# One edge record per unit, transposed attributes and a vector bias in a two-layer graph network

### What does this kernel compute?

```python
h = relu(layernorm(x))
# layer 0
act_neighbor = segment_sum((h @ W_neighbor)[src] * edge_weight[:, None], dst)
x = x + h @ W_self + act_neighbor + bias
h = relu(layernorm(x))
# layer 1 (h0, h1: parts of h)
r = silu(edge_attr_16 @ M1); r = silu(r @ M2); r = silu(r @ M3)
tpw = (r @ M4).reshape(-1, 4, 64)
m0e, m1e = products of tpw, (h0 @ W_up0)[src], (h1 @ W_up1)[src], edge_attr_4
msg0, msg1 = segment_sum(m0e, dst), segment_sum(m1e, dst)
x = x + normalized(update(msg0, msg1, h0, h1))
```

### What does the change do?

The host pads the edge arrays to a whole number of units, packs source, target and weight of a unit into one record of 24 words to a partition, and lays the attributes out transposed. The kernel's tail tables and their loads go. The queue of loads fetches the record of unit i + 3 in iteration i, when unit i's one-hot matrices are made and its gathers have landed; the attribute and tile loads of iteration i stand behind it in the queue, as they stood behind the three loads before. TensorE no longer transposes attributes, VectorE no longer copies them, and the bias is added to the tile's `x` by VectorE in place of a matmul with a matrix of ones.

```diff
-    tails = ((src_tail, src), (dst_tail, dst), (w_tail, weight), (a4_tail, attr4), (a16_tail, attr16))
...
-                        sp.wait_ge(s_tail, 16 * len(tails))
-                        for tab, of in tails:
...
-                act.wait_ge(s_zw, 1)
-                for tab, of in tails:
...
-                def load_idx(u, k9, i):
-
-                    for j in range(2):
-                        sp.wait_ge(got1[(i + 1) % 2][j], k9 * (16 * G))
-                    sp.dma_start(idx_1[:, i % 3, :].rearrange("p (j g) -> p j g", g=G), unit_of(src_u, u)).then_inc(idx_in[i % 3], 16)
-
-                def load(u, use, i):
-
-                    s = i % 2
-                    sp.wait_ge(hot1[s], use)
-                    sp.dma_start(dsti_1[:, s, :].rearrange("p (j g) -> p j g", g=G), unit_of(dst_u, u)).then_inc(dst_in[s], 16)
-                    sp.dma_start(wgt[:, s, :].rearrange("p (j g) -> p j g", g=G), unit_of(w_u, u)).then_inc(dst_in[s], 16)
+                def load_rec(u, k9, use, i):
+
+                    if i >= 3:
+                        sp.wait_ge(hot1[(i + 1) % 2], use)
+                        sp.sem_inc(s_turn, 1)
+                        for j in range(2):
+                            sp.wait_ge(got1[(i + 1) % 2][j], k9 * (16 * G))
+                    sp.dma_start(rec_i[:, i % 3, :], row_of(rec, u)).then_inc(rec_in[i % 3], 16)
 
                 def load_attr(w, b, turn):
 
-                    sp.wait_ge(attr_tp, turn - 1)
-                    sp.dma_start(attr[:, b, :].rearrange("p (j n) -> p j n", j=2), unit_of(a16_u, w)).then_inc(attr_in[b], 16)
+                    sp.wait_ge(z1_ready, turn - 1)
+                    sp.dma_start(attr[:, b, :], row_of(attr16, w)).then_inc(attr_in[b], 16)
...
                         for i in range(U):
-                            load_idx(start + (k * U + (i + 1)), k * UP + i // 2, i + 1)
-                            load(start + (k * U + i), pz * R1 + k * UP + i // 2, i)
+                            done = k * UP + i // 2 + 1
+                            load_rec(start + (k * U + (i + 3)), done, pz * R1 + done, i + 3)
                             for m in range(V_SUM[i], V_SUM[i + 1]):
                                 load_attr(k * VU + (m + 3), (m + 3) % 2, pz * NU + k * VU + (m + 3))
...
-                def turn_attr(b, turn, half):
+                def first(b, half, r3_before):
 
                     pe.wait_ge(attr_in[b], half * 16 + 16)
-                    nc.tensor.transpose(ps[:, ZB, 0:P], attr[:, b, :], ident[:, :]).then_inc(attr_tp, 1)
-
-                def first(turn, r3_before):
-
-                    pe.wait_ge(attr_copied, turn + 1)
                     pe.wait_ge(r3_ready, r3_before)
                     for q in range(4):
-                        mm = nc.tensor.matmul(ps[:, ZA, q * P:(q + 1) * P], m1_sb[:, q, :], attr_t, start=True, stop=True)
+                        mm = nc.tensor.matmul(ps[:, ZA, q * P:(q + 1) * P], m1_sb[:, q, :], attr[:, b, :], start=True, stop=True)
                     mm.then_inc(z1_ready, 1)
...
                     pe.wait_ge(tile_ht, turn + 1)
-                    nc.tensor.matmul(tile_ps[0:TR, :], ones[:, 0:TR], bias_sb[:, :], start=True, stop=False)
                     for b in range(2):
-                        mm = nc.tensor.matmul(tile_ps[0:TR, :], hT[:, b * P:b * P + TR], ws_sb[:, b, :], start=False, stop=(b == 1))
+                        mm = nc.tensor.matmul(tile_ps[0:TR, :], hT[:, b * P:b * P + TR], ws_sb[:, b, :], start=(b == 0), stop=(b == 1))
...
-                def copy_attr(turn, z1):
-
-                    dve.wait_ge(attr_tp, turn + 1)
-                    dve.wait_ge(z1_ready, z1)
-                    nc.vector.tensor_copy(attr_t, ps[:, ZB, 0:P]).then_inc(attr_copied, 1)
...
                     nc.vector.tensor_copy(hT.rearrange("p (b n) -> p b n", b=2)[:, :, 0:TR],
                                           tile_ps.rearrange("p (b n) -> p b n", b=2)[:, :, 0:TR]).then_inc(tile_ht, 1)
+                    nc.vector.tensor_tensor(xt_in[0:TR, :], xt_in[0:TR, :], bias_sb[0:TR, :], ALU.add).then_inc(tile_xb, 1)
```

More of the change, by code:

```diff
@@ L84, in bc, with build @@
     return ap.to_broadcast(shape)
-def build(nc, x, src, dst, attr16, attr4, weight, w_self, w_nb, bias, w_up0, w_up1, m1, m2, m3, m4,
+def build(nc, x, src, dst, attr16, attr4, weight, rec, w_self, w_nb, bias, w_up0, w_up1, m1, m2, m3, m4,
           w_lin0, w_lin1, w_sc0, w_sc1, wc0, wc1, w_b0, w_b1, gamma0, beta0, gamma1, out):
@@ L95, in build, with units @@
     r_tab = nc.dram_tensor("r_tab", [NU, P, 4 * P], F32).ap()
[L96 to L100, removed]
-    tails = ((src_tail, src), (dst_tail, dst), (w_tail, weight), (a4_tail, attr4), (a16_tail, attr16))
-    E0 = (NU - 1) * 2 * SC
[L105 to L114, removed]
+    def units(full):
+        if len(full.shape) == 1:
+            return full.rearrange("(u j p g) -> u p j g", j=2, p=P, g=G)
+        return full.rearrange("(u j p g) f -> u p j (g f)", j=2, p=P, g=G)
+    E0 = (NU - 1) * 2 * SC
+    src_u, dst_u, a4_u = units(src), units(dst), units(attr4)
     def unit_of(view, u):
-        if isinstance(u, int) and u == NU - 1:
-            return view[1]
-        return view[0][ds(u, 1), :, :, :].rearrange("o p j g -> (o p) j g")
+        return view[ds(u, 1), :, :, :].rearrange("o p j g -> (o p) j g")
     def row(ap):
@@ L185, in build @@
         s_wts2 = sem("s_wts2")
-        s_tail = sem("s_tail")
         s_chk_in = sem("s_chk_in")
@@ L210, in build @@
         zeros = acc[:, 0, 0:(NPAD - N) * D // P]
-        wts = [(ws_sb[:, :, :], w_self.rearrange("(k p) n -> p k n", p=P)), (bias_sb[0:1, :], bias.unsqueeze(0))]
+        wts = [(ws_sb[:, :, :], w_self.rearrange("(k p) n -> p k n", p=P)), (bias_sb[:, :], bias.unsqueeze(0).to_broadcast([P, D]))]
         for g in range(8):
@@ L292, in _ @@
                 sp.wait_ge(s_hst, 32 * NCH)
-                sp.wait_ge(s_tail, 32 * len(tails))
             @block.gpsimd
@@ L345, in _ @@
                 dve.sem_inc(s_zx, 1)
-                for to, value in ((m1_sb[:], 0.0), (m2_sb[:], 0.0), (m3_sb[:], 0.0), (bias_sb[:, :], 0.0), (cst, 0.0), (neg, -1)):
-                    nc.vector.memset(to, value).then_inc(s_v0, 1)
-                count[0] += 6
+                for to in (m1_sb[:], m2_sb[:], m3_sb[:]):
+                    nc.vector.memset(to, 0.0).then_inc(s_v0, 1)
+                count[0] += 3
                 step(nc.vector.memset(eps_sb[:, :], EPS))
@@ L482, in build @@
         xt_in, ht_in, hT = (flat23[:, 11784 + k * D:11784 + (k + 1) * D] for k in range(3))
-        attr_t = flat23[:, 12552:12680]
         r1 = mlp[:, 0:512]
@@ L497, in build @@
         rel_1 = edge_sb[:, 864:872]
-        idx_1 = edge_sb[:, 872:896].bitcast(I32).rearrange("p (s k) -> p s k", s=3)
-        dsti_1 = edge_sb[:, 896:912].bitcast(I32).rearrange("p (s k) -> p s k", s=2)
-        wgt = edge_sb[:, 912:928].rearrange("p (s k) -> p s k", s=2)
+        rec_1 = edge_sb[:, 1120:1192].rearrange("p (s k) -> p s k", s=3)
+        rec_i = rec_1.bitcast(I32)
         cols = edge_sb[:, 928:1088].rearrange("p (a c) -> p a c", a=5)
@@ L517, in edge_sem @@
             return done_sems[-1]
-        idx_in = [edge_sem(f"idx_in{n}") for n in range(3)]
-        dst_in = [edge_sem(f"dst_in{s}") for s in range(2)]
+        rec_in = [edge_sem(f"rec_in{n}") for n in range(3)]
         got1 = [[edge_sem(f"got1_{s}{j}") for j in range(2)] for s in range(2)]
@@ L530, in build @@
         attr_in = [edge_sem(f"attr_in{b}") for b in range(2)]
-        attr_tp, attr_copied, z1_ready, r1_ready, z2_ready, r2_ready, z3_ready, r3_ready = (
-            edge_sem(n) for n in ("attr_tp", "attr_copied", "z1_ready", "r1_ready", "z2_ready", "r2_ready", "z3_ready", "r3_ready"))
+        z1_ready, r1_ready, z2_ready, r2_ready, z3_ready, r3_ready = (
+            edge_sem(n) for n in ("z1_ready", "r1_ready", "z2_ready", "r2_ready", "z3_ready", "r3_ready"))
         r3_stored = [edge_sem(f"r3_stored{b}") for b in range(2)]
-        tile_in, tile_tp, tile_ht, tile_self, tile_x1, x1_stored = (
-            edge_sem(n) for n in ("tile_in", "tile_tp", "tile_ht", "tile_self", "tile_x1", "x1_stored"))
+        tile_in, tile_tp, tile_ht, tile_self, tile_xb, tile_x1, x1_stored = (
+            edge_sem(n) for n in ("tile_in", "tile_tp", "tile_ht", "tile_self", "tile_xb", "tile_x1", "x1_stored"))
         group_in, group_step, group_f, group_tp, group_cols = (
@@ L551, in edges_of @@
             return tab[ds(g * GE, GE)].rearrange("(c e) -> c e", e=P)
-        IDX_USES = [(2 * R1 - n + 2) // 3 for n in range(3)]
+        REC_USES = [(2 * R1 - n + 2) // 3 for n in range(3)]
         with nc.Block() as block:
@@ L593, in _ @@
                     start = sp.value_load(start_i[0:1, 0:1], min_val=0, max_val=OFF)
-                    sp.dma_start(idx_1[:, 0, :].rearrange("p (j g) -> p j g", g=G), unit_of(src_u, start)).then_inc(idx_in[0], 16)
+                    for i in range(3):
```

(92 more changed lines are left out.)

7 lines of the change are left out of this document (removed).

### What does the profiler show before the change?

How to read it: one execution, slowest core, us unless ns; L and a number is a source line. 1 busy time by engine, 2 the same in 40 slices (tenths; PEclk the granted TensorE clock), 3 DMA queues, 4 the chain that set the end, 5 groups by cost and what they waited for, 6 DMA issues and landing times. The chain is left out here.

```text
span 4094.2 us, 88515 instructions
## 1 busy us (share of the span) xinstructions
PE 3707.7 (91%) x23398; PEld 2857.7 (70%) x23398; DVE 2875.4 (70%) x7520; ACT 2035.3 (50%) x6662; POOL 2868.0 (70%) x3000
## 2 busy tenths in 40 slices
PE   3999999999999999987999999999999999999974
PEld 2787787878788787875666666666666666666654
DVE  6656556565756656456888888888888888888866
ACT  4434434343434434255555555555565565555532
POOL 5777777777777777707777777777777777777702
PEclk9999999999999999999999999999999999999987
DMA  6655556565655556575444444444444444444423
GB/s 208 172 147 160 155 153 168 141 171 142 173 152 157 162 146 174 146 236 148 132 133 134 133 133 132 133 133 134 132 133 132 133 135 133 132 132 133 132 81 114
DMA packets 633403, 596.45 MB, mean 146 GB/s; under 512 B 414102, under 2 KB 485927, under 8 KB 632376
## 3 DMA queue, kind: packets, MB, share of 16 engines
q0 software_dynamic: 142384, 386.86, 33.5%
q1 hardware_dynamic: 453156, 146.30, 14.5%
q10 hardware_dynamic: 37576, 59.98, 4.3%
HBM read 500.61 MB, written 92.25 MB: 145 GB/s over the span
## 5 line engine op out<-in xcount | busy, mean ns | idle before, releaser
L1191 POOL DMA_INDIRECT work<-up_tab,work x1616 | 1539.5, 953 | 496.7 <-issue 451.7
L1474 ACT ACTIVATE work<-work 128x64 f32<-128x64 f32 x4848 | 1201.4, 334 | 835.4 <-DMA work<-up_tab,work 835.4
L628 POOL DMA_INDIRECT acc<-h_tab,edge_sb x1328 | 1255.4, 945 | 457.1 <-issue 425.8
L1502 PE MATMUL ps<-mlp,work 128*128 128x128 f32 x3232 | 763.4, 318 | 151.5 <-DVE work L1547 141.0
L1502 PEld LDWEIGHTS ps<-mlp,work 128*128 128x128 f32 x3232 | 491.5, 192 | 480.4 <-issue 290.8
L1489 PE MATMUL ps<-m_diag,work 128*128 128x512 f32 x1616 | 802.4, 619 | 10.1 <-DMA work<-r_tab 10.1
L820 PEld LDWEIGHTS ps<-work,acc 128*128 128x128 f32 x5312 | 669.3, 193 | 186.4 <-issue 168.0
L820 PE MATMUL ps<-work,acc 128*128 128x128 f32 x5312 | 681.5, 276 | 10.8 <-DVE work L953 10.8
L1505 PE MATMUL ps<-mlp,work 128*128 128x32 f32 x3232 | 628.5, 277 | 0.0
L1504 PE MATMUL ps<-mlp,work 128*128 128x32 f32 x3232 | 497.2, 236 | 0.0
L1505 PEld LDWEIGHTS ps<-mlp,work 128*128 128x128 f32 x3232 | 492.8, 193 | 0.0
(11 more groups left out here) (241 smaller groups left out, 4076.7 us busy)
## 6 DMA issues: line engine op xcount, KB each, us to landing
r_tab<-acc ACTq DMA_DIRECT2D x202, 256.0 KB
work<-r_tab SPq DMA_DIRECT2D x202, 256.0 KB, 3.0
work<-up_tab,work POOLq DMA_INDIRECT x1616
acc<-h_tab,edge_sb POOLq DMA_INDIRECT x1328
mlp<-in_edge_attr SPq DMA_DIRECT2D x198, 64.0 KB
h_tab<-work SPq DMA_DIRECT2D x10, 640.0 KB, 6.7
work<-x_tab SPq DMA_DIRECT2D x1, 6400.0 KB, 21.2
x_tab<-mlp ACTq DMA_DIRECT2D x50, 125.0 KB
```

What stands on the lines that cost most here:

```text
L628: pool.indirect_dma_start(out=rows_1[:, s, q, :], out_offset=None, in_=h_tab, in_offset=bass.IndirectOffsetOnAxis(ap=idx_1[:, i % 3, q:q + ...
L1191: pool.indirect_dma_start(out=rows_g[:, s, q, :], out_offset=None, in_=table, in_offset=bass.IndirectOffsetOnAxis(ap=idx[:, s, q:q + 1], a ...
L1474: last = nc.scalar.activation(x1s[:, j, v, g, :], rows_g[:, s, q, (v + 1) * C:(v + 2) * C], ACT.Copy, scale=sh[:, s, a:a + 1])
L1502: nc.tensor.matmul(bank[:, 0:4 * W], pair[:, 2, :], hot[:, 1:5, :].rearrange("p a w -> p (a w)"), start=(g == 0), stop=False)
```

### How fast was the old version?

| | before |
|---|---|
| median of 3 runs (lowest to highest) | 4101.23 us (4094.8 to 4106.37) |
| the profiled execution's own time | 4095.95 us |
| its span | 4094.2 us |
| PE (TensorE matmul) busy | 3707.7 us, 91% |
| DVE (VectorE) busy | 2875.4 us, 70% |
| ACT (ScalarE) busy | 2035.3 us, 50% |
| POOL (GpSimd) busy | 2868.0 us, 70% |
| gathers of the first edge loop (POOL) | 1,328, 945 ns mean |
| gathers of the second edge loop (POOL) | 1,616, 953 ns mean |
| packets of DMA queue q1 (plain loads and stores) | 453,156 for 146.30 MB |

### Faster or slower?

The edit hardly moved the run time (-0.39%).

The changed kernel takes 4085.40 us (median of 13 runs, 4080.28 to 4089.67) against 4101.23 us (median of 13 runs, 4091.83 to 4112.21) for the kernel before: a ratio of 0.9961, 95% interval 0.9952 to 0.997. It is 16 us faster; 27 us were forecast.

The account below looks back on a forecast made before the run. The prediction took GpSimd's gather pace to bound the first edge loop, with the second untouched. Savings of 20 + 6 + 1 = 27 us gave 4101 - 27 = 4074 us, 8 times in 10 between 4056 and 4097 us.

Parts of the forecast that it names:

- GpSimd sets the pace: First edge loop: 1,328 gathers, each 1.245 us from start to start, need 1,653 us.
- The 29 us that could be won: First edge loop: of 427.5 us idle before gathers, 398 are regular gaps; only some 29 us are not gather pace.
- these come mostly from TensorE: First edge loop: the 29 us come mostly from TensorE, which frees the gathered rows late.
- 20 of them back: First edge loop: without transposes, copy waits and bias matmuls TensorE gains slack, returning 20 of the 29 us.
- The rival that the prediction named: Load queue waits for gathers, starving TensorE: 2 us in each of 45 tiled units, 4155 us; slower by over 0.3%: 0.10.
- 6 us at the loop's end: End of first edge loop: without late target and weight loads the tile chain ends with the gathers, saving 6 us.
- 1 us at the start: Kernel start: five small loads and their fills go, saving 1 us.

### Why was the prediction right in direction, though its two larger terms failed?

**The main cause.** The gain of 16 us is what the order of the load queue left of a larger one. The record load (one load of source, target and weight for a unit) waits for its unit's one-hot matrices and gathers, and it stands ahead of the attribute and tile loads in a queue that runs in order. Records and padded arrays alone, in the change's load order, took 4127.4 us, 0.6% more than the kernel before; taking the transposes and bias matmuls off TensorE as well brought that to 4085.4 us, a gain of 42 us. Put back one at a time, the bias matmul cost 4.5 us and the transposes 12 us, far less than the 42 us of both; and without the records, with three loads per unit, the lighter TensorE gave no gain at all (4098.9 us). With the same loads in the other order, attributes and tiles first (the good order), the kernel took 4071.0 us, and 4071.6 us with all of the TensorE work back. The price of the order is 56 us with that work and 14 us without (59 and 12 us by the ratios to the kernel before, since the runs stood on different chips).

**GpSimd sets the pace: right.** The prediction held that the loop can't be shorter than its 1,328 gathers at 1.245 us. With the loads in the good order, no gap between two gathers was longer than 0.34 us, and the loop took 1659.1 us with TensorE's extra work and 1660.9 us without it.

**The 29 us that could be won: somewhat too many.** The forecast took 29 us of the loop as not gather pace. The undisturbed loop measures 1,327 steps in 1659.1 us, 1.250 us each, so in the trace of the kernel before, with 1681.95 us, it was 23 us. The rounded 945 ns and 0.30 us made the difference.

**That these come mostly from TensorE: not what the trace says.** Of GpSimd's 26.8 us of waits for TensorE before the change, most are regular gaps of 0.30 us. Of the 23.4 us above that gap, the profile puts 6.4 us (6 gaps) down to TensorE, 1.2 us to a late source load and 15.8 us (24 gaps) to nothing that it shows. With the good load order all of them were gone, with TensorE's work as much as without it.

**20 of them back: the step that failed.** The prediction reasoned that less work on TensorE frees the gathered rows sooner. In the traces the loop became 6.9 us shorter, not 20: TensorE's waits for the rows of tiles rose from 6.6 us to 83.9 us, and what GpSimd waited for TensorE above its regular gap fell only from 6.4 us to 5.9 us. The rival that the prediction named, the load queue that waits for the unit's own gathers and starves TensorE, was the true mechanism, working together with the gain. It had set 2 us for each of 45 tiled units, 90 us, and TensorE's waits came close to that (38 waits, 2.2 us each); but TensorE had slack, and the order's price was 14 us of the time. The prediction had also named only the gathers as what the queue would wait for; the longer wait was for VectorE's one-hot matrices, 785.6 us against 518.0 us.

**6 us at the loop's end: wrong.** The forecast laid the late last tile to late target and weight loads. They are gone, and the stretch from the last gather's start to the next stage grew from 18.7 to 20.7 us; with the three loads of before put back into the changed kernel it was 15.6 us. The last tile's load can't start before the tile ahead of it is done, because there is one buffer, and its rows came to TensorE 8.2 us after its issue. With the loads in the good order the stretch was 16.9 us, and with a second buffer as well 14.3 us (one trace each).

**1 us at the start: about right.** The first gather starts 2.2 us earlier, and 2.5 us earlier in the kernel before with padded arrays alone. That kernel was 0.06% to 0.33% faster than the one before by its interval, so some of the 16 us beyond the start may be the padding's; the runs don't separate it.

**Why the time still came within the range.** That is owed to the width of the range, whose upper end lay only 4 us below the kernel before, more than to the terms. In place of 20, 6 and 1 us the two traces show 6.9, -2.0 and 2.2 us, and with -0.7 us in the rest they account for 6.5 us only; how the other 9 us of the medians divide between the loop and its end is not shown.

**What TensorE's busy share hid.** From 300 to 1500 us TensorE was busy for 1159.67 us before the change, which looks like a full engine. The kernel with the good load order and all of that work (first answer below) and the one without it (second) were busy for 1165.53 and 1126.45 us, and took the same time. Columns: busy us of PE, PEld, DVE, ACT, POOL, each with its instructions; granted clock; DMA share; GB/s.

```profile
300.00:1500.00 1200.00, 1165.53 (x7985) 956.14 (x7984) 725.14 (x2150) 493.54 (x1105) 907.55 (x961) 1.00 0.54 158
```

```profile
300.00:1500.00 1200.00, 1126.45 (x7748) 931.14 (x7747) 693.90 (x2041) 492.19 (x1099) 907.80 (x960) 0.99 0.54 158
```

The Trainium skill, "Trainium Kernel Development and Optimization", section "Performance Expectations", says that matmul busy time is a bad measure of how near a kernel is to its limit, since matmuls are pipelined. These runs agree that it is a bad measure: at 97% busy TensorE still kept GpSimd's pace, with 961 gathers in the stretch against 960.

### What carries over to other kernels?

In a queue that runs its waits in order, every load stands behind the waits of all loads ahead of it: put the load with the most slack and the latest condition last, and read the queue's own waits, not only the engines'. Fetching further ahead gives room only if the loads with less room go first. When an engine off the pace is relieved and the pace-setter's stalls don't move, look for the wait that the relieved engine now sits in before taking more work off it.

### What did the runs show of the hardware that was not expected?

- The three kernels without gaps between gathers, those with the good load order, ranged over 1.8 us (4069.96 to 4071.72 us), 3.5 us and 8.4 us from run to run, in 5 or 6 runs each. Those with gaps ranged over 9.4 us (the changed kernel, 13 runs) to 23.4 us (before the change 20.4 us, 4091.8 to 4112.2 us), but for one with three short gaps only, 2.7 us. That the gaps make the time vary is a guess from this.
- GpSimd's gathers kept 1.250 to 1.254 us from start to start in these three kernels, with the transposes and bias matmuls on TensorE or without them.
- Gaps of up to 2.07 us between gathers, which the profile puts down to nothing, stood in every kernel with stalls (at 737.89 us before the change, at 857.95 us after it; 0.54 us at most where stalls were few) and in none of those with the good order. In the first edge loop of every trace they come before the second gather of a unit, where the kernel has no wait for rows or records, and only in units 27, 40, 66, 79, 92, 118, 131 and 157 (counted from 0): 13 units, 104 gathers, or a multiple of that apart. They took 9.9 us of the 23.4 us above pace before the change, and 6.8 us of 14.7 us after it. What makes them was not tried.
